# Attention products with the exponentials stationary and V with a column of ones moving, in place of V and a block of ones stationary

## The diff under test

The operands of the second product change sides. For each key tile, head and block of 128 queries there is now one matmul whose stationary operand is the 128x128 block of exponentials and whose moving operand is 65 columns: V of that head and a column of ones. The result has queries on partitions, the 65th column being the softmax denominator; PV takes the two banks that PV and SU had. V is stored in DRAM with 66 columns a head and key tile, the ones written once into the staging tile. At the end of a group VectorE takes the reciprocal of 8 columns and multiplies PV by it into a bf16 tile (item N); four transposes on TensorE (new item A, which takes its turn in the OV banks) and a VectorE copy bring it into `ao`. ScalarE has no work at the end of a group. `wanted`, which shares out the other units, drops the term of 5.7 at a group's start and its constant goes from 1.3 to 0.9.

```diff
@@ -29,10 +29,11 @@
 NPJ = 4
 NCAST = NPJ + 32
 LS = 4
+VW = 66
 NW = 7
 
 
-COST = {"T": 3, "V": 8, "K": 8, "Q": 8, "P": 8, "X": 1, "G": 3, "F1": 8, "F2": 8, "U": 3}
+COST = {"T": 3, "V": 8, "A": 1, "K": 8, "Q": 8, "P": 8, "X": 1, "G": 3, "F1": 8, "F2": 8, "U": 3}
 BY_ACT = ("Q", "P", "F1")
 
 
...
@@ -270,9 +271,8 @@
         return [512 - max(2 * m + i - 4 * qc, 0) * 128 for i in range(2)]
 
     exps = sum(0.8 + 2 * w * 4.3 / 1024 for w in widths(min(d + 1, ND - 1)))
-    norm = 5.7 if DS[d][3] == 0 else 0.0
-    own = sum(widths(min(d + 1, ND - 1))) / 512 + 2 * sum(widths(d)) / 512 + 1.3
-    return exps + norm - own
+    own = sum(widths(min(d + 1, ND - 1))) / 512 + 2 * sum(widths(d)) / 512 + 0.9
+    return exps - own
 
 
 def placed(d0, n, units, aux):
...
@@ -323,7 +323,7 @@
                 plan.append(("PV", d))
                 plan += later
                 g = group(*DS[d][:3])
-                later = [("M", g)] if GROUPL[g] == d else []
+                later = [("A", g)] if GROUPL[g] == d else []
                 if later:
                     plan.append(("N", g))
                 d += 1
...
@@ -461,7 +461,7 @@
     w2_t = nc.dram_tensor("w2_t", [NC, 4, 128, D], BF16, kind="Internal")
     k_d = nc.dram_tensor("k_d", [R, NHP, 128, T], BF16, kind="Internal")
     q_d = nc.dram_tensor("q_d", [R, NHP, 128, T], BF16, kind="Internal")
-    v_d = nc.dram_tensor("v_d", [R, NHP, 128, T], BF16, kind="Internal")
+    v_d = nc.dram_tensor("v_d", [R, NHP, 128, NT * 2 * VW], BF16, kind="Internal")
     x2_d = [nc.dram_tensor(f"x2_d{i}", [T, D], F32, kind="Internal") for i in range(R)]
     h2_d = [nc.dram_tensor(f"h2_d{i}", [T, D], BF16, kind="Internal") for i in range(R)]
     id_d = [nc.dram_tensor(f"id_d{i}", [T, 16], I32, kind="Internal") for i in range(R)]
...
@@ -521,13 +520,13 @@
         h1T = [sb(f"h1T{i}", [128, NC * 512], BF16) for i in range(2)]
         attb = [sb(f"attb{i}", [128, 1024], BF16) for i in range(4)]
         qt = [sb(f"qt{i}", [128, 512], BF16) for i in range(2)]
-        stage = region("stage", 16384 + NW * 2048)
-        wring = [stage[:, 16384 + i * 2048:16384 + (i + 1) * 2048].bitcast(BF16) for i in range(NW)]
+        stage = region("stage", 16640 + NW * 2048)
+        wring = [stage[:, 16640 + i * 2048:16640 + (i + 1) * 2048].bitcast(BF16) for i in range(NW)]
         kt_ = [stage[:, i * 4096:(i + 1) * 4096].bitcast(BF16) for i in range(2)]
-        vt_ = [stage[:, 8192 + i * 4096:8192 + (i + 1) * 4096].bitcast(BF16) for i in range(2)]
+        vt_ = [stage[:, 8192 + i * 4224:8192 + (i + 1) * 4224].bitcast(BF16) for i in range(2)]
         wfs = [stage[:, i * 4096:(i + 1) * 4096].bitcast(F32) for i in range(NW)]
         kqs = [sb(f"kqs{i}", [128, 512], BF16) for i in range(4)]
-        vst = sb("vst", [128, 2048], BF16)
+        vst = sb("vst", [128, 4 * 4 * 2 * VW], BF16)
         xin = sb("xin", [128, D], F32)
         hpb = sb("hpb", [128, D], BF16)
         pf = sb("pf", [128, D], F32)
...
@@ -547,9 +546,9 @@
         x2f = sb("x2f", [128, D], F32)
         zf = sb("zf", [128, D], F32)
         hf = sb("hf", [128, D], BF16)
-        rec = [sb(f"rec{i}", [128, 512], F32) for i in range(2)]
-        pvs = sb("pvs", [128, 512], F32)
-        iota = rec[0][:, 0:128]
+        rcp = sb("rcp", [128, 8], F32)
+        aot = [sb(f"aot{i}", [128, 512], BF16) for i in range(2)]
+        iota = aot[0].bitcast(F32)[:, 0:128]
 
         XB = [xin, pf, xr, x2f]
         HB = [hpb, h2t]
...
@@ -577,8 +576,8 @@
             return (LX[j % LS], LH[j % LS], LZ[j % LS]) if in_sets(r, j) else (x2f, hf, zf)
 
         PS = [es.enter_context(nc.psum_tensor(f"PS{i}", [128, 1024], F32)).ap() for i in range(2)]
-        PV = es.enter_context(nc.psum_tensor("PV", [128, 512], F32)).ap()
-        SU = es.enter_context(nc.psum_tensor("SU", [128, 512], F32)).ap()
+        PV = es.enter_context(nc.psum_tensor("PV", [128, 1024], F32)).ap()
+        PVq = PV.rearrange("p (h q j) -> p h q j", h=2, q=4)
         OV = [es.enter_context(nc.psum_tensor(f"OV{i}", [128, 512], F32)).ap() for i in range(2)]
         OVb = [o.bitcast(BF16) for o in OV]
 
...
@@ -633,20 +632,14 @@
                     e.wait_ge(sem[f"d_v{g % 2}"], 16 * (g // 2 + 1))
                     if g > 0:
                         e.wait_ge(sem["v_pc"], g)
-                        e.wait_ge(sem["a_nl"], g)
-                last = GROUPL[g] == d
                 for s, kt, n0, dg in geometry(d):
                     for hh in range(2):
-                        e.matmul(
-                            out=PV[hh * 64:(hh + 1) * 64, n0:512],
-                            lhsT=vt_[g % 2][:, kt * 128 + hh * 64:kt * 128 + hh * 64 + 64],
-                            rhs=attb[s % 4][:, hh * 512 + n0:(hh + 1) * 512],
-                            start=(kt == 0), stop=(last and s % 2 == 1), tile_position=(0, hh * 64))
-                    for hh in range(2):
-                        mm = e.matmul(
-                            out=SU[hh * 64:(hh + 1) * 64, n0:512], lhsT=ones,
-                            rhs=attb[s % 4][:, hh * 512 + n0:(hh + 1) * 512],
-                            start=(kt == 0), stop=(last and s % 2 == 1), tile_position=(0, hh * 64))
+                        for q in range(n0 // 128, 4):
+                            mm = e.matmul(
+                                out=PVq[:, hh, q, 0:HD + 1],
+                                lhsT=attb[s % 4][:, hh * 512 + q * 128:hh * 512 + (q + 1) * 128],
+                                rhs=vt_[g % 2][:, (kt * 2 + hh) * VW:(kt * 2 + hh) * VW + HD + 1],
+                                start=(kt == 0 and q == 0), stop=(kt == 4 * qc + 3))
                 mm.then_inc(sem["t_pv"], 1)
 
             def weights(it):
...
@@ -709,10 +702,16 @@
                         mm = e.matmul(out=ov, lhsT=wt[:, ci * 128:(ci + 1) * 128],
                                       rhs=h1T[ch % 2][:, ci * 512:(ci + 1) * 512],
                                       start=(ci == 0), stop=(ci == NC - 1))
+                elif kind == "A":
+                    g = it[1]
+                    e.wait_ge(sem["v_pc"], g + 1)
+                    for q in range(4):
+                        mm = e.transpose(out=ovb[:, q * 128:(q + 1) * 128],
+                                         in_=aot[g % 2][:, q * 128:(q + 1) * 128], identity=ident_b)
                 elif kind == "P":
                     r, tt, hv = it[1:]
                     qc, t = tt // 4, tt % 4
-                    e.wait_ge(sem["v_ao"], group(r, qc, NHP - 1) + 1)
+                    evacuated(e, UIX[("A", group(r, qc, NHP - 1))])
                     if r == 0 and qc == 0:
                         e.wait_ge(sem["v_ca"], NPJ)
                     for hp in range(NHP):
...
@@ -784,7 +783,7 @@
             e.tensor_scalar(out=maskT, in0=iota, scalar1=iotac, scalar2=NEG,
                             op0=ALU.is_gt, op1=ALU.mult)
             e.tensor_scalar(out=ltm, in0=iota, scalar1=iotac, scalar2=None, op0=ALU.is_lt)
-            e.memset(ones, 1.0)
+            e.memset(vst, 1.0)
             e.wait_ge(sem["v_c"], 1)
             e.tensor_copy(out=ident_b, in_=ident_f).then_inc(sem["v_cc"], 1)
             for i in range(2):
...
@@ -830,19 +829,24 @@
                 if kind == "N":
                     g = it[1]
                     e.wait_ge(sem["t_pv"], GROUPL[g] + 1)
-                    if g > 0:
-                        e.wait_ge(sem["v_ao"], g)
-                    e.tensor_copy(out=pvs, in_=PV).then_inc(sem["v_pc"], 1)
-                elif kind == "M":
+                    e.reciprocal(out=rcp.rearrange("p (h q) -> p h q", h=2), in_=PVq[:, :, :, HD]
+                                 ).then_inc(sem["v_rp"], 1)
+                    if g >= 2:
+                        computed(e, ("A", g - 2))
+                    e.wait_ge(sem["v_rp"], g + 1)
+                    e.tensor_tensor(out=aot[g % 2].rearrange("p (q h j) -> p h q j", q=4, h=2),
+                                    in0=PVq[:, :, :, 0:HD],
+                                    in1=rcp.rearrange("p (h q) -> p h q", h=2).unsqueeze(3).to_broadcast([128, 2, 4, HD]),
+                                    op=ALU.mult).then_inc(sem["v_pc"], 1)
+                elif kind == "A":
                     g = it[1]
                     r, qc, hp = DS[GROUP0[g]][:3]
+                    computed(e, it)
                     if hp == 0 and g >= 2 * NHP:
                         c = r * NQC + qc - 2
                         computed(e, ("P", c // NQC, 4 * (c % NQC) + 3, 1))
-                    e.wait_ge(sem["a_nm"], g + 1)
-                    e.wait_ge(sem["v_pc"], g + 1)
-                    e.tensor_tensor(out=ao[qc % 2][:, hp * 512:(hp + 1) * 512], in0=pvs, in1=rec[g % 2],
-                                    op=ALU.mult).then_inc(sem["v_ao"], 1)
+                    e.tensor_copy(out=ao[qc % 2][:, hp * 512:(hp + 1) * 512], in_=OVb[BANK[it]][:, 0:512]
+                                  ).then_inc(sem["v_ov"], 1)
```

(22 more changed lines are left out.)

## The program it belongs to

```python
def layer(x):                                   # x: (32, 2048, 1024) f32
    # attention: 16 heads of 64, causal
    q, k, v = split_heads(layernorm(x) @ w_qkv)
    att = softmax(where(causal, q @ k.T / 8, -inf))
    x = x + layernorm(merge_heads(att @ v) @ w_proj)
    # mixture of depths: the top half of the tokens of a sequence, by score
    h = layernorm(x)
    top_scores, top_idx = top_k(h @ w_router, 1024)
    sel = h[top_idx]
    up = sigmoid(top_scores) * (gelu(sel @ W1 + b1) @ W2 + b2)
    return x + layernorm(h.at[top_idx].add(up))
```

## Where the time went without the edit

| | before |
|---|---|
| time, median of 3 (lowest to highest) | 3482.4 us (3464.78 to 3565.85) |
| profiled execution: its own time, span of its slowest core | 3448.77 us, 3446.9 us |
| mean granted TensorE clock of that core | 0.949 |
| busy share of the span: PE, DVE, ACT, POOL | 86%, 40%, 52%, 26% |
| chain that ended last: PE, DVE, issue, DMA, ACT, POOL | 63%, 10%, 9%, 7%, 6%, 3% |
| busy time of the matmuls of PV (L640), SU (L646), scores (L614), mask (L624) | 467.1, 444.6, 383.1, 103.5 us |
| exponentials on ACT (L1127) | 1186.4 us |

### Its profile

One profiled execution on the slowest core, in us unless ns is written; L12 is line 12 of the kernel. 1 busy time (PEld: TensorE's weight loads), 2 busy tenths in 40 slices (PEclk: granted clock), 3 DMA queues, 4 the chain that ended last, 5 costly groups with the idle time before them and its releaser, 6 DMA issues.

```text
span 3446.9 us, 58302 instructions; the slowest of 8 cores (3413.8 to 3446.9 us)
## 1 busy us (share of the span) xinstructions
PE 2951.4 (86%) x17927; PEld 1234.5 (36%) x17927; DVE 1369.5 (40%) x2592; ACT 1791.8 (52%) x2186; POOL 890.4 (26%) x1447
## 2 busy tenths in 40 slices
PE   4888999877799999977789999987679998786996
PEld 2333333332343343333233343333234333232442
DVE  4454553457512422456612422445741212373222
ACT  3355778645445656744445546654454656840230
POOL 1233433233301411333401311233330111223211
PEclk9999999988899999999899999998899999997998
DMA  7678977453555654555465564555445644544664
GB/s 226 195 208 247 280 247 237 156 162 118 165 147 158 230 169 139 186 182 169 138 184 157 188 212 146 168 166 193 133 150 153 187 142 127 182 142 128 186 184 135
DMA packets 270310, 604.99 MB, mean 176 GB/s; under 512 B 31512, under 2 KB 89984, under 8 KB 269632
## 3 DMA queue, kind: packets, MB, share of 16 engines
q1 hardware_dynamic: 188368, 325.67, 32.4%
q0 software_dynamic: 81648, 275.60, 23.4%
HBM read 428.63 MB, written 172.52 MB: 174 GB/s over the span
## 4 chain that ended last, share of the span: by engine, by line
PE 63%; DVE 10%; issue 9%; DMA 7%; ACT 6%; POOL 3%; DVEq 0%; another core or an unknown queue 0%; ACTq 0%; POOLq 0%; SPq 0%
PE OV L740 12%; PE OV L752 12%; PE OV L709 10%; PE PV L640 6%; PE PS L614 6%; PE OV L719 5%; PE SU L646 5%; ACT attb L1127 4%; PE OV L694 4%; DVE st L774 3%; DMA gt<-h_d,idr 2%; PE PS L624 2%; DMA xin<-x 2%; DVE g_sel L816 1%; DVE g_sel L821 1%
## 5 line engine op out<-in xcount | busy, mean ns | idle before, releaser
L1127 ACT ACTIVATE attb<-PS,cpool 128x1024 bf16<-128x1024 f32 (+3 forms) x1280 | 1186.4, 981 | 659.9 <-PE PS L624 363.4
L640 PE MATMUL PV<-attb,stage 128*64 128x512 bf16 (+3 forms) x2560 | 467.1, 367 | 26.1 <-DVE pvs L835 22.7
L752 PE MATMUL OV<-zg,stage 128*128 128x512 bf16 x2048 | 469.4, 381 | 23.3 <-DVE g_ut L889 16.5
L614 PE MATMUL PS<-qt,stage 64*128 64x512 bf16 (+3 forms) x2560 | 383.1, 356 | 104.1 <-ACT attb L1127 96.6
L740 PE MATMUL OV<-g_sel,stage 128*128 128x512 bf16 x2048 | 449.3, 381 | 21.8 <-ACT zg L1182 19.0
L646 PE MATMUL SU<-attb,ones 128*64 128x512 bf16 (+3 forms) x2560 | 444.6, 355 | 0.0
L1182 ACT ACTIVATE zg<-OV,b1c 128x512 bf16<-128x512 f32 x256 | 175.4, 687 | 325.4 <-PE OV L740 325.2
L709 PE MATMUL OV<-h1T,stage 128*128 128x512 bf16 x1152 | 288.5, 399 | 60.0 <-DVE kqs L862 16.9
L1200 POOL TENSOR_SCALAR lcol<-st 128x1 f32<-128x1 f32 x160 | 46.5, 291 | 1129.9 <-DVE st L777 1127.4
L740 PEld LDWEIGHTS OV<-g_sel,stage 128*128 128x128 bf16 x2048 | 199.1, 98 | 267.4 <-issue 34.0
L752 PEld LDWEIGHTS OV<-zg,stage 128*128 128x128 bf16 x2048 | 191.6, 98 | 277.3 <-issue 68.5
(11 more groups left out here) (157 smaller groups left out, 3084.5 us busy)
## 6 DMA issues: line engine op xcount, KB each, us to landing
stage<-w_t SPq DMA_DIRECT2D x512, 256.0 KB
stage<-wqk_t SPq DMA_DIRECT2D x144, 256.0 KB
xin<-x POOLq DMA_DIRECT2D x60, 512.0 KB
xr<-x POOLq DMA_DIRECT2D x60, 512.0 KB
x_d<-xr POOLq DMA_DIRECT2D x60, 512.0 KB, 3.7
y<-pf POOLq DMA_DIRECT2D x60, 512.0 KB
v_d<-vst POOLq DMA_DIRECT2D x32, 512.0 KB
k_d<-kqs POOLq DMA_DIRECT2D x128, 128.0 KB
```

What stands on the lines that cost most here:

```text
L614: mm = e.matmul(out=PS[s % 2][:, hh * 512 + n0:(hh + 1) * 512], lhsT=kt_[g % 2][hh * 64:hh * 64 + 64, kt * 128:(kt + 1) * 128], rhs=qt[g % ...
L640: e.matmul(out=PV[hh * 64:(hh + 1) * 64, n0:512], lhsT=vt_[g % 2][:, kt * 128 + hh * 64:kt * 128 + hh * 64 + 64], rhs=attb[s % 4][:, hh * ...
L752: mm = e.matmul(out=ov, lhsT=wt[:, f8 * 128:(f8 + 1) * 128], rhs=zg[:, ft * 512:(ft + 1) * 512], start=(ft == 0), stop=(ft == NF - 1))
L1127: e.activation(out=attb[s % 4].rearrange("p (h q) -> p h q", h=2)[:, :, n0:512], in_=PS[s % 2].rearrange("p (h q) -> p h q", h=2)[:, :, n0 ...
```

## On the chip

Faster: a run takes 2.8% less time than it did.

The changed kernel takes 3368.2 us (median of 4 runs, 3345.8 to 3383.0); the kernel before took 3438.4, 3464.8 and 3482.4 us beside it. The ratio is 0.972, 95% interval 0.966 to 0.978: 98 us, or 2.8%, faster. The profiled execution took 3365.85 us, its slowest core 3364.0 us.

The account below looks back on a forecast made before the run. The prediction took TensorE's start-to-start time as the bound: products save 131 us, transposes return 29, two thirds reach the end, ScalarE's relief adds 15: (131 - 29) x 0.67 + 15 = 83 us less, so 3400 us, 8 times in 10 between 3290 and 3520.

Parts of the forecast that it names:

- cheaper products on the engine that sets the pace: Second product on TensorE: 479 us a core before, 348 us after, so 131 us less.
- TensorE sets the pace, so count start to start, not busy time: Old products on TensorE: 0.44 us per full tile, 1088 full-tile equivalents, so 479 us, not 912 by busy times.
- The distance between two new product matmuls: New products on TensorE: 57 ns if the weight load sets the pace, near 30 if moving columns do; 40 taken.
- the saving of the products: 8704 new product matmuls on TensorE at 40 ns take 348 us in place of 479, 131 less.
- The transposes: Group ends on TensorE: 512 added transposes give back 29 us of the saving.
- Two thirds of the TensorE saving reach the end: Whole kernel: (131 - 29) x 0.67 reaches the end, as waits on scores and evacuations grow a little.
- 15 us for ScalarE's relief, since the sharing gets smoother: Group ends on ScalarE: 157 us of ln and exp go, mostly beside TensorE's work; 15 us counted.
- A pair of load and matmul takes 80 ns, so the kernel ends near 3690 us: New products: load not hidden behind 65 columns, products cost 696 us, 217 more; slower by over 2% had chance 0.17.
- At 57 ns it stays within 2%, near 3480: New products at 57 ns from start to start: kernel near 3480 us; within 2% had chance 0.33.

Follow-up runs that it names:

- run 56: Not a run: in "such pairs run 56 ns apart" the word is a verb; pairs of load and matmul of 128 columns start 56 ns apart.

## Review

### Why the forecast held, and which of its terms were off

The main cause of the measured outcome is TensorE time of the products. The exchange of operands took the products of a full double step (two tiles of 128 keys against 512 queries, two heads) from 0.99 to 0.58 us, 223 us over a core's 544 such steps; the way from the last matmul of the unit before to the first product fell from 0.31 to 0.22 us, 58 us over 640 double steps; the new transposes cost 41. With 128 columns streamed in place of 65, which by the same count puts 223 us of that work back and leaves the sharing of the units and ScalarE's work as changed, the kernel took 3452.5 and 3454.2 us, as the kernel before (3437.9 to 3473.8), against 3345.8 to 3383.0 us for the changed one. With only the exchange made, and ScalarE's passes and the old sharing kept, it took 3402.1 and 3412.0 us, 60 of the 98 us.

The forecast said 3400 us, faster by 83 from a median of 3482, with 3290 to 3520 as its range. It was 3368, inside the range, and the step that carried the forecast, cheaper products on the engine that sets the pace, is the cause. That the size came near is partly luck, as two errors offset each other. Point by point:

- "TensorE sets the pace, so count start to start, not busy time": right. The busy times of the two old product groups add up to 912 us, since their matmuls overlap; by starts they took 0.99 us x 544 = 539 us. Who counts 912 against the 392 us busy after expects 520 us of savings; there were 223.
- The distance between two new product matmuls was put at 40 ns, between 57 and near 30. It is 30 ns: the 128x128 load costs nothing that shows beside 65 columns. This is the mis-sized term: the saving of the products was put at 131 us and is 223, and 8704 x 0.010 = 87 of the 92 us between them are this distance. (The old products were put at 0.88 us a full double step, without the 0.1 us of the change to the scores, which both kernels have.) The Trainium skill, page "TensorE: Matmul & The Clock Gate", section "Wait — 56ns, not 53.3ns?", gives N / 2.4 + 2.5 ns for warm matmuls of N columns and a floor near 25 ns; the measured 56, 30 and 25 ns for 128, 65 and 33 columns agree with it. The same page, section "Back-to-back issue gap", gives about 81 ns for a stream of load and matmul pairs of 128 columns; here such pairs run 56 ns apart, and the measurement decides.
- The forecast had no term for what stands ahead of the products. From the start of the last matmul of another unit to the first product it took 0.31 us before and 0.22 after: 58 us more were saved.
- The transposes were put at 29 us and take 41: four in 0.32 us with the change to the next work, where 57 ns each had been counted. In all the forecast had 131 - 29 = 102 us less TensorE work, and there were 240.
- "Two thirds of the TensorE saving reach the end": too much. Of the 240 us that the whole change saved, 98 came through, 41%; with the exchange alone 60, 25%; of the 223 us put back by 128 moving columns 87, 39%; and of 43 us more, taken away by streaming 33 columns, so that half of V's columns are left out of most sums (3356.0 and 3370.5 us), none. The too small saving and the too large share offset each other, which is why the sum came out near.
- "15 us for ScalarE's relief, since the sharing gets smoother": the size was off and the terms can't be parted. With ScalarE's two passes put back the kernel took 18 us more, which the spread between runs could make, with the old sharing of the other units 44 more, and with both 40 more. The new sharing assumes that ScalarE has nothing to do at a group's end; each is worth little alone, both together some 40 us.
- "A pair of load and matmul takes 80 ns, so the kernel ends near 3690 us", the way to the other side: it did not happen, at 30 ns. Its time doesn't follow from its terms either: 217 us for the products and 29 for the transposes on 3482 us give 3728 in full, and 3647 at two thirds.
- "At 57 ns it stays within 2%, near 3480": with 128 moving columns the matmuls start 56 ns apart, and the kernel took 3453 us, a ratio of 0.999. This came out as said.

Where did the rest of the 240 us go? The two profiled executions show it; their slowest cores differ by 83 us. TensorE's time without a matmul rose by 106.7 us, from 495.5 to 602.2. Its time at 1.2 GHz rose by 173 us, from 352 to 525. By the trace's records of matmuls and clock, a matmul was under way in 200 of those 352 us and in 317 of those 525. Work done at half the speed takes at most twice as long, so the lower clock costs at most (317 - 200) / 2 = 58 us (an estimate). The balance then closes: 240 - 58 = 182 us less busy time, where the pages have 189.6, and 189.6 - 106.7 = 83.

With 128 columns the balance closes too: 223 us come back, and with matmuls in 219 us at 1.2 GHz the clock gives back up to (317 - 219) / 2 = 49: 174 us more busy time, where the pages have 173.3, while the time without a matmul falls by 85 us. With 33 columns 43 us of work go, and with matmuls in 396 us at 1.2 GHz the clock costs up to 40 more; TensorE's busy time fell by 20 us, its time without a matmul rose by 10, and none of the 43 us is clear of the spread in the kernel's time.

The clock goes with the product work: 352 us at 1.2 GHz before, 380 with the work put back, 525 after, 624 with still less. One such stretch is over 1567 to 1588 us of the changed kernel: TensorE stood 15 us waiting for VectorE and was busy 6.6 of 21 us, at a mean clock of 0.51. The Trainium skill, page "TensorE: Matmul & The Clock Gate", section "What's actually happening", names the two levels of 1.2 and 2.4 GHz for a cold and a warm array; the trace agrees, with nothing between 0.5 and 1 in its records. How much the waits alone would cost is not shown: no run here changed the waits without the clock. What ends the waits is shown: VectorE's and ScalarE's chains and DMAs, whose work the change left nearly alone (VectorE 1369.5 us busy before and 1364.0 after, the exponentials on ScalarE 1186.4 and 1187.2), while TensorE has less work to put beside them.

### What to carry to other kernels

When both operands of a product can be stationary, compare the forms by the distance from one matmul's start to the next, not by busy time: here 16 matmuls of 65 moving columns with fresh 128x128 weights (0.48 us) replace 8 half-array matmuls of 512 columns in four pairs (about 0.88 us and the change to the scores), and the softmax denominators come for one more column. Count the changes to and from the neighbouring work as well: 0.09 us at each of 640 places was a quarter of the saving here. Where the busiest engine already waited 14% of the time, 25% to 41% of a saving on it reached the end here; the next saving may bring nothing, as the 43 us saved by streaming 33 columns did. Numbers that share work among gaps are best changed together with the work that they assume: the new ones gave nothing measurable beside the old ScalarE passes, and 44 us without them.

### What the runs showed of the hardware

- Matmuls with a new 128x128 bf16 stationary each start 56, 30 and 25 ns apart for 128, 65 and 33 moving columns at the full clock. Between 65 and 33 columns hardly anything is left to save. That a load lasting 101 ns by the records can be had every 25 to 30 ns was not expected.
- After a matmul of 512 columns with a 128x128 stationary, the first product with a 128x64 stationary starts 0.31 us later, and one with a 128x128 stationary 0.22 us later (medians of 309 and 216 ns).
- Less TensorE work in the products made the granted clock lower, not only the engine idler: the mean is 0.949, 0.945, 0.922 and 0.907 on the slowest cores for product blocks of 0.99, 0.99 (0.89 and the 0.1 of the change to the scores), 0.58 and 0.49 us. A saving on TensorE is partly paid back at 1.2 GHz: by the estimate above up to 58 of 240 us, and up to 40 of the 43 us that 33 columns save.
